# Products of the identity in TensorE's waits, in the last layer and round two sparse stages

## The edit

A helper `bridge` issues n products of the identity with itself into PSUM columns that nothing reads. It is called at fixed places of TensorE's program, before a wait or at an end of a block; nothing waits for its products, and the other engines' programs stay as they were. Calls with 0 issue nothing. One wait for `u_done` is added ahead of one of the calls.

```diff
+def bridge(pe, st, spare, n):
+    for _ in range(n):
+        pe.matmul(spare, st.ident[:, :], st.ident[:, :], start=True, stop=True, skip_group_check=True)
...
 # dispatch_phase, TensorE
             last.then_inc(found_made, 1)
+            bridge(pe, st, pos_ps[:, 0:P], 16)
             pe.wait_ge(found_kept, 1)
...
 # routed_moe_phase, TensorE
+            bridge(pe, st, h_ps[:, 0, 0:P], 14)
             turn(0)
+            bridge(pe, st, h_ps[:, 0, 0:P], 4)
             for e in range(E8):
                 up(e)
                 if e + 1 < E8:
                     turn(e + 1)
                 down(e)
+            bridge(pe, st, h_ps[:, 0, 0:P], 30)
...
 # the next layer's dense stage, TensorE
             turn(0)
+            bridge(pe, st, h_ps[:, 0, 0:P], 6)
             up(0, {1: lambda: turn(1), 3: lambda: turn(2), 5: lambda: turn(3)})
...
 # last_stage, TensorE
+    spare = room.ps[:, 7, 3 * P:4 * P]
...
                 if i < NT:
+                    bridge(pe, st, spare, 40 if i == 1 else 0)
                     gate_up(i)
                 if i + 1 < NT:
+                    bridge(pe, st, spare, 24 if i == 3 else 0)
                     turn_in(i + 1)
...
 # l3_phase, TensorE
             def qkv_part(tp):
+                if (t, p) == (HALF, 0):
+                    bridge(pe, st, spare(O_BANK), 18)
             def attn_turn(t):
+                bridge(pe, st, spare_of(t), before_turn.get(t, 0))
             def score(t):
+                bridge(pe, st, spare_of(t), before_score.get(t, 0))
             def weigh(t):
+                bridge(pe, st, spare_of(t), before_weigh.get(t, 0))
             def wo_turn(t):
+                if t == 0:
+                    bridge(pe, st, spare(0), 3)
+                if t == HALF + 1:
+                    pe.wait_ge(u_done, HALF)
+                    bridge(pe, st, spare(1), 6)
             def f2(ti):
+                if (t, i) == (0, 0):
+                    bridge(pe, st, spare(0), 32)
...
+            spare = lambda bank: ps[:, bank, 3 * P:4 * P]
+            spare_of = lambda t: spare(0 if t >= HALF - 1 else O_BANK)
+            before_turn = {1: 3, HALF: 26, HALF + 1: 3}
+            before_score = {t: 2 for t in range(HALF + 4, NT)} | {1: 4, HALF + 1: 4}
+            before_weigh = {t: 2 for t in range(HALF + 3, NT)} | {HALF - 1: 4}
...
             last_in, last_rest = ffn.tensor(pe)
+            bridge(pe, st, spare(O_BANK), 24)
```

## The computation

```python
def plin(x, w, b):
    return expmap0(logmap0(x) @ w + b)
...
def fp4_linear(x, w):
    xq = fp4_quant_dequant(x)
    wq = fp4_quant_dequant(w)
    return jnp.einsum('bsk,nk->bsn', xq, wq)
```

## The kernel as it stood

| | |
|---|---|
| median of 3 runs | 2302.34 us (2300.75 to 2304.26) |
| the profiled execution's own time | 2303.31 us |
| its span | 2301.5 us |
| TensorE busy / VectorE busy / ScalarE busy | 2024.5 / 1326.2 / 987.8 us |
| mean granted clock of TensorE | 0.926 of full speed |
| last layer, from the end of the second sparse stage's products | about 1700 us to the end |

### Its profile

The page is one execution under the profiler, slowest core; times in us unless marked ns, Lnnn a source line. Parts: engine busy times, 40 slices in busy tenths (PEclk is TensorE's granted clock), DMA queues, the critical chain, the costliest instruction groups (busy, mean ns, idle before and its releaser), DMA issues. The chain is left out here.

```text
span 2301.5 us, 33745 instructions
## 1 busy us (share of the span) xinstructions
PE 2024.5 (88%) x13199; PEld 1628.8 (71%) x13199; DVE 1326.2 (58%) x2444; ACT 987.8 (43%) x1947; POOL 348.6 (15%) x276
## 2 busy tenths in 40 slices
PE   5699799999899999999999997589966767798798
PEld 3399688888687888888888786479953555456465
DVE  2576456878674455455464313655647457365796
ACT  2244454655453544544544322244433345464332
POOL 2168201323100000000000001047830000000000
PEclk7799899999999999999999998689987866899899
DMA  2655213233015122122000001445562002010000
GB/s 84 209 150 149 50 37 108 80 107 99 13 38 123 27 47 52 35 49 62 23 15 22 25 17 41 146 139 131 127 156 59 2 1 56 19 58 1 0 10 28
DMA packets 110104, 149.39 MB, mean 65 GB/s; under 512 B 6824, under 2 KB 92375, under 8 KB 109560
## 3 DMA queue, kind: packets, MB, share of 16 engines
q1 hardware_dynamic: 98780, 129.07, 19.0%
q0 software_dynamic: 11168, 18.18, 3.9%
HBM read 124.08 MB, written 23.15 MB: 64 GB/s over the span
## 5 line engine op out<-in xcount | busy, mean ns | idle before, releaser
L1866 DVE TENSOR_TENSOR m_h_lo<-m_hf,m_h_hi 128x512 fp32r<-128x512 f32 x256 | 173.7, 691 | 310.8 <-ACT m_hf L1841 307.0
L1838 ACT ACTIVATE m_h_hi<-m_h_ps,m_bT 128x512 fp32r<-128x512 f32 x256 | 177.0, 691 | 366.7 <-PE m_h_ps L396 346.9
L708 POOL DMA_INDIRECT token_sums<-e_y,slot_row x56 | 185.7, 3316 | 97.7 <-DVE e_y L828 81.6
L1841 ACT ACTIVATE m_hf<-m_h_ps,m_bT 128x512 f32<-128x512 f32 x256 | 175.0, 684 | 0.0
L787 ACT ACTIVATE e_h_hi<-e_h_ps,e_b1T 128x320 fp32r<-128x320 f32 (+1 forms) x128 | 77.9, 609 | 162.9 <-PE e_h_ps L396 157.7
L1519 DVE TENSOR_TENSOR c_h_lo<-c_hf,c_h_hi 128x512 fp32r<-128x512 f32 x120 | 92.0, 774 | 89.8 <-ACT c_hf L1469 89.0
L840 DVE TENSOR_TENSOR e_h_lo<-e_hf,e_h_hi 128x320 fp32r<-128x320 f32 (+1 forms) x128 | 72.5, 584 | 110.4 <-ACT e_hf L790 110.4
L1325 POOL TENSOR_TENSOR cT<-cT,c_yg 128x128 f32 x88 | 76.7, 872 | 269.5 <-DVE c_yg L1537 255.8
L1466 ACT ACTIVATE c_h_hi<-c_h_ps,c_b 128x512 fp32r<-128x512 f32 x88 | 62.2, 707 | 106.5 <-PE c_h_ps L396 105.9
L396 PE MATMUL m_y_ps<-m_h_hi,l_w_1hi 128*128 128x512 f32 x256 | 100.2, 391 | 3.4 <-issue 3.4
L396 PE MATMUL m_y_ps<-m_h_hi,l_w_0hi 128*128 128x512 f32 x256 | 99.7, 389 | 1.4 <-ACT m_gT L1852 1.4
(11 more groups left out here) (703 smaller groups left out, 5414.4 us busy)
## 6 DMA issues: line engine op xcount, KB each, us to landing
cT<-in_L_ffn_W_dram SPq DMA_DIRECT2D x30, 1024.0 KB, 5.3
res<-in_L_cond_ew_dram SPq DMA_DIRECT2D x22, 1024.0 KB, 5.1
cT<-in_L_ffn_w_dram SPq DMA_DIRECT2D x16, 1024.0 KB, 5.6
res<-gates_rows SPq DMA_DIRECT2D x8, 1024.0 KB, 14.9
token_rows<-d_tok SPq DMA_DIRECT2D x2, 2112.0 KB, 10.6
token_sums<-res SPq DMA_DIRECT2D x2, 2048.0 KB, 8.1
res<-token_sums SPq DMA_DIRECT2D x8, 512.0 KB, 5.5
cT<-modulation_rows SPq DMA_DIRECT2D x8, 512.0 KB, 6.1
```

The source lines that it names most:

```text
L708: pool.indirect_dma_start(out=sums, out_offset=bass.IndirectOffsetOnAxis(ap=st.slot_row[0:r, e, j:j + 1], axis=0), in_=y[0:r, e % 2, j, :] ...
L1838: act.activation(hs[0][:, f, :], h_ps[:, f % HB, :], ACT.Relu, bias=bT[:, at:at + 1])
L1841: act.activation(hf[:, f % HB, :], h_ps[:, f % HB, :], ACT.Relu, bias=bT[:, at:at + 1]).then_inc(act_done, 1)
L1866: dve.tensor_tensor(hs[1][:, f, :], hf[:, f % HB, :], hs[0][:, f, :].bitcast(F32), ALU.subtract).then_inc(h_ready, 1)
```

## Expected

No single engine was taken to bound the kernel where the change acts: TensorE, VectorE and ScalarE wait for each other. Gains of 15, 2 and 8 us make 25 us, less 5 us taken off: 2282 us, range 2266 to 2298 us.

## Measured

Faster: a run takes 0.58% less time than it did.

The kernel with the fills took 2295.82 us (median of 7 runs, 2286.79 to 2303.09), the kernel before 2304.72 us in runs beside it (2300.75 to 2311.22). The ratio is 0.9942, with a 95% interval of 0.9925 to 0.9959: faster by 0.6%, about 13 us by the ratio and 9 us by the medians. The forecast was 2282 us, 20 us less than before.

The account below looks back on a forecast made before the run.

Parts of the forecast that it names:

- its largest term: Four stretches inside the last layer: 15 us of TensorE's low-clock time on the chain of waits comes back.
- 15 us from four stretches inside the last layer: Low-clock time there, together about 29 us; three quarters of the first two and a third of the others counted.
- 5 us had been taken off: Deduction from 25 us for thin stretches whose clock falls despite filling, and products still running when awaited data comes.
- 2 us behind one long wait: After the gap at 2004 us eight entries took 3.78 us, the next eight 1.73 us: 2 us more to win.
- counted among the gains: The layer's last stage was one of four starts that together give perhaps 8 us more.
- Perhaps 8 us elsewhere: Four other starts (the layer's start, its last stage, both sparse stages) give perhaps 8 us more together.
- the way to a slower kernel: Fillers before waits inside attention rounds overrun by a third of their time; nothing won, 2313 us; slower had chance 0.09.
- the 0.54 us a product: Cost of each filling product if TensorE's clock falls anyway.
- about 60 small products and some twenty more places: Forecast's counts: about 60 small products inside the attention rounds; some twenty gaps filled besides the 5.38 us one.
- a product at 0.27 us: One filling product at the full clock, two 128-column entries; 18 take about 5 us and fit the 5.38 us gap.

## Afterwards

### Why the prediction was right in direction and too large in size

The main cause: products of the identity in TensorE's waits keep its clock at 2.4 GHz (1.00 over a fill of 9.10 us), so that the real products behind the wait run at that clock, and where they lie on the path the kernel ends sooner. With 26 products ahead of a turn, four of its entries took 0.66 us instead of 1.11 us. It is the work in the fill and not the order of the program: with the same number of products at the same places, cut from 128 columns to 4, the kernel took 2323.3 us, 0.9% longer than without any. Part of that is fills that overran their waits. But the 18 products ahead of the ninth tile's q/k/v products lasted no longer with 4 columns (4.08 us against 4.18 us) and left as much of the wait, and there too the clock fell to 0.50 and the four entries behind took 2.08 us instead of 1.13 us. With the full fills the kernel was 0.6% faster (0.9942, 0.9925 to 0.9959).

- **Forecast 20 us, measured about 13 us by the ratio.** 2295.8 us lies within the range of 2266 to 2298 us, near its end. The direction and the mechanism stood. That the sum came this near is in part luck: its largest term was some five times too large, while about 3 us that were won between 1720 and 1779 us, behind the 18 products, stood in none of its terms.
- **The term that was too large: 15 us from four stretches inside the last layer.** The forecast took it that three quarters of the low-clock time of the first two stretches would go, and a third of that of the last two. By the starts of ScalarE's instructions, in four traces with these fills, the 25 us stretch from 1775 us won 2.1 us and the one from 1850 us 1.5 to 2.1 us, while the two between 1900 and 1950 us together lost 0.7 to 1.1 us: about 3 us instead of 15. The clock fell in spite of the fills in many places. It was 0.64 between 1900 and 1925 us, where fills of two products (0.71 us) stand ahead of waits of which up to 5.55 us were left. 5 us had been taken off for that and for overruns; that was too little. The fills inside the last layer and in its last stage alone were worth 5.1 us (ratio 0.9978).
- **2 us behind one long wait: right.** With 32 products in it the first eight entries behind took 1.99 us instead of 3.78 us, and ScalarE's program won 2.0 us there in all five traces with that fill.
- **What more filling gave.** With longer fills in the last layer's waits, and 59 products in place of 40 and 24 in its last stage, the kernel took 2284.3 us (0.9900, 0.9882 to 0.9919). In its trace the last layer ahead of its last stage was 16.9 us shorter than before, against 7.1 us with the change as it stands. So a gain of the forecast's size was to be had in the layer, but less than half of it in the four stretches: 2.7 and 4.5 us in the first two, and nothing between 1900 and 1950 us (50.2 us against 49.9 us), though the clock rose in the first half of that from 0.50 to 0.98. Whether VectorE and ScalarE set the pace there, or the fill that overran took back what the clock gave, stays open.
- **The last stage was counted among the gains and lost 3.2 us.** 40 products ended 4.60 us before their wait, the clock fell in that rest, and 16 entries took 7.60 us as before (7.63 us); with 59 products they took 5.00 us. The other 24 products won 1.76 us at once, but TensorE only came to wait for VectorE longer, 3.48 us instead of 0.89 us. The clock fell in that wait, 12 entries took 4.59 us instead of 2.95 us, and VectorE then waited 2.64 us instead of 0.30 us. Without both fills the stage took 168.7 us, as before the change; with both it took 171.8 and 171.9 us in two traces. A page of the Trainium skill, "TensorE: Matmul & The Clock Gate", section "HAM oscillation — how this bites in real kernels", tells of this pattern, in which each long wait makes the next group of products start at the lower clock; these rows agree.
- **Perhaps 8 us elsewhere: about right, at another place.** The fills of the sparse stages, of the dense stage behind the first, and at the start of the last layer, alone, were worth 9.7 us (0.9958, 0.9943 to 0.9973). The traces show 4.5 to 6.1 us of lead in the first sparse stage and the dense stage behind it, against 1.7 us without these fills. At the start of the last layer nothing that lasted was won: the first eight entries took 5.49 us with the change as before it, and where they took 4.39 us, in the kernel with these fills alone, ScalarE's program was still no further ahead at 1779 us. The second sparse stage went both ways. Where the rest of the 9.7 us lies stays open.
- **An overrun of the fills, the way to a slower kernel, came in small.** Of the 31 fills 8 leave no idle time behind them, six of these ahead of the weighing products of attention. Two of them, of two products each, took 1.15 us on the chain of waits, near the 0.54 us a product that the forecast had feared. They lie in the work between 1900 and 1950 us, which lost 0.7 to 1.1 us; with no fill inside the layer it lost nothing. The forecast spoke of about 60 small products and some twenty more places; there are 45 and thirty. At the full clock it put a product at 0.27 us, and it measured 0.23 us (48 entries in 5.52 us). With 4 columns the overruns were large: the clock fell within the fill, and 80 entries took 14.34 us instead of 9.10 us.
- **What can't be told.** The runs of one kernel spread by up to 16 us. In the last layer ahead of its last stage the gain was 1.3 to 9.3 us in four executions with the same fills inside it. The same page of the Trainium skill, section "Part 1: The HAM clock gate", says that the number of slow products differs between runs of one kernel; the traces agree: with the same 24 products ahead of them, the first eight entries of the last layer took 5.49, 4.47, 5.49 and 4.39 us in four traces.

### What to carry to other kernels

Fill a wait nearly to its end or leave it: what counts is the idle time that is left behind the fill. A rest of 4.60 us cost as much as the unfilled 13.54 us, while behind a rest of 1.37 us the products ran at the full clock. Where there is no wait, a fill only makes the path longer. Give the filler full columns: with 4 columns the clock fell in it, and 80 entries took 14.34 us instead of 9.10 us. Where another engine paces the stage, a gain of TensorE only turns into a longer wait further on, which then needs a fill too; look for it in the trace before counting it. A granted clock that rises is not yet time: a stretch can go from 0.50 to 0.98 and last as long as before.

### What the runs showed of the hardware

- A record of TensorE as busy doesn't say that its clock is up. In 13.00 us of the fill with 4 columns TensorE and its weight loads were recorded busy for 13.00 us, and the granted clock was 0.58; with 128 columns it was 1.00 over a fill of 9.10 us. "TensorE: Matmul & The Clock Gate" of the Trainium skill, section "Part 1: The HAM clock gate", says that the clock follows how busy the engine has been; the measurement says that busy in the records isn't that.
- A product of 4 columns is hardly shorter than one of 128: 12 entries took 1.40 us against 1.50 us, both at a granted clock of 1.00.
- The last stage repeats in detail from run to run (171.8 and 171.9 us with both fills, 168.7, 168.7 and 169.1 us without), while the first 95 us, where the programs are the same, differ by up to 5.1 us.
